# Attention over 64 jobs: the q projection in two column groups, its parts copied to the other row group

## The edit

The q projection of a job is made like the k projection: two 64-column groups, each for 512 of the 1024 queries, into one bank instead of two. After the split into high and low parts, rows 0 to 63 hold queries 0 to 511 and rows 64 to 127 hold queries 512 to 1023; four DMAs per job copy each half of each part to the other row half, as slot 1 of the tile. The score products take their query tile from slot 0 or 1. The split is done for two items (q, k) in place of three; the weights of q are held once, not doubled; the value projection no longer shares a bank with q and its wait for q's split is gone.

```diff
-        self.w_q = sb("w_q", [P, HEADS, 2, DIM // 2])
+        self.w_q = sb("w_q", [P, HEADS, DIM // 2])
...
-        for copy in range(2):
-            sp.dma_start(self.w_q[:, :, copy, :], self.g.w1_qk[0].rearrange("p (h d) -> p h d", h=HEADS)).then_inc(self.w_in, 16)
+        sp.dma_start(self.w_q[:].rearrange("p h d -> p (h d)"), self.g.w1_qk[0]).then_inc(self.w_in, 16)
...
-        q_parts = [[sb(f"q_part{n}{k}", [P, SEQ], F32R) for k in range(2)] for n in range(2)]
+        q_parts = [[sb(f"q_part{n}{k}", [P, 2, BANK], F32R) for k in range(2)] for n in range(2)]
...
+        def q_tile(J, k, c, w):
+
+            return q_parts[J % 2][k][HALVES[c], (w // 4 + c) % 2, w % 4 * P:(w % 4 + 1) * P]
...
+                def swap_halves(J):
+                    sp.wait_ge(whole_done, 2 * J + 1)
+                    sp.wait_ge(lo_done, 2 * J + 1)
+                    for part in q_parts[J % 2]:
+                        for c in range(2):
+                            sp.dma_start(part[HALVES[1 - c], 1, :].bitcast(F32), part[HALVES[c], 0, :].bitcast(F32)).then_inc(q_in[J % 2], 16)
+
+                swap_halves(0)
                 for J in range(JOBS):
                     load_output(J)
                     spread_values(J)
+                    if job(J + 1):
+                        swap_halves(J + 1)
...
                 def low(J):
-                    for n in range(3):
-                        pool.wait_ge(whole_done, 3 * J + n + 1)
+                    for n in range(2):
+                        pool.wait_ge(whole_done, 2 * J + n + 1)
...
                     if w == 0:
-                        pe.wait_ge(lo_done, 3 * (J + 1))
+                        pe.wait_ge(lo_done, 2 * (J + 1))
+                        pe.wait_ge(q_in[J % 2], 64 * (J // 2 + 1))
...
-                            mm = pe.matmul(score_bank(k, c), q_parts[J % 2][of_q][rows, w * P:(w + 1) * P],
+                            mm = pe.matmul(score_bank(k, c), q_tile(J, of_q, c, w),
...
-                    if n < 2:
-                        mm = pe.matmul(split_bank(n), w_q[:, head].rearrange("p c d -> p (c d)"),
-                                       g.hT[:, tok + n * BANK:tok + (n + 1) * BANK], start=True, stop=True)
-                    else:
-                        for c, rows in enumerate(HALVES):
-                            mm = pe.matmul(g.ps[rows, 4 + K_BANK, :], w_k[:, head, :], g.hT[:, tok + c * BANK:tok + (c + 1) * BANK],
-                                           start=True, stop=True, tile_position=(0, 64 * c))
+                    for c, rows in enumerate(HALVES):
+                        mm = pe.matmul(split_bank(n)[rows, :], (w_q, w_k)[n][:, head, :], g.hT[:, tok + c * BANK:tok + (c + 1) * BANK],
+                                       start=True, stop=True, tile_position=(0, 64 * c))
...
                         if w == 1 and job(J + 1):
                             project(J + 1, 0)
-                            project(J + 1, 1)
                         if w == 2 and job(J + 1):
                             if job(J - 2):
                                 pe.wait_ge(y_out, J - 1)
-                            project(J + 1, 2)
+                            project(J + 1, 1)
                             if J % 2:
-                                pe.wait_ge(whole_done, 3 * (J + 1) + 1)
                                 values(J + 1)
...
                         if w == 3 and job(J + 1):
-                            split(J + 1, 2)
+                            split(J + 1, 1)
...
                         if w == 1 and job(J + 1):
                             split(J + 1, 0)
-                            split(J + 1, 1)
```

More of the change, by code:

```diff
@@ L802, in prepare @@
                            pattern=[[1, SEQ + (TB - 1) * P]], channel_multiplier=-1).then_inc(self.ready, 1)
-        pool.wait_ge(self.w_in, 64)
+        pool.wait_ge(self.w_in, 48)
         pool.tensor_scalar(self.w_q[:], self.w_q[:], -0.125, None, ALU.mult).then_inc(self.ready, 1)
@@ L843, in attention1 @@
         w_out_done = sem("w_out_done")
+        q_in = [sem(f"q_in{n}") for n in range(2)]
         scores_done, min_done, probs_done, turned = sem("scores_done"), sem("min_done"), sem("probs_done"), sem("turned")
@@ L855, in job @@
             return 0 <= J < JOBS
-        Q_BANKS, K_BANK, V_BANK = (2, 3), 0, (1, 2)
+        Q_BANK, K_BANK, V_BANK = 3, 0, (1, 2)
         def split_bank(n):
-            return item_bank(Q_BANKS[n] if n < 2 else K_BANK)
+            return item_bank((Q_BANK, K_BANK)[n])
         def part_of(J, n, k):
-            return q_parts[J % 2][k][:, n * BANK:(n + 1) * BANK] if n < 2 else k_parts[J % 2][k][:]
+            return (q_parts[J % 2][k][:, 0, :], k_parts[J % 2][k][:])[n]
+        def q_tile(J, k, c, w):
+            return q_parts[J % 2][k][HALVES[c], (w // 4 + c) % 2, w % 4 * P:(w % 4 + 1) * P]
         with nc.Block() as block:
@@ L893, in low @@
                 def low(J):
-                    for n in range(3):
-                        pool.wait_ge(whole_done, 3 * J + n + 1)
-                        pool.tensor_tensor(part_of(J, n, 1), whole[(3 * J + n) % 2][:], part_of(J, n, 0).bitcast(F32), ALU.subtract)\
+                    for n in range(2):
+                        pool.wait_ge(whole_done, 2 * J + n + 1)
+                        pool.tensor_tensor(part_of(J, n, 1), whole[(2 * J + n) % 2][:], part_of(J, n, 0).bitcast(F32), ALU.subtract)\
                             .then_inc(lo_done, 1)
@@ L974, in _ @@
                 pe.wait_ge(ready, 3)
-                for n in range(3):
+                for n in range(2):
                     project(0, n)
-                pe.wait_ge(whole_done, 1)
                 values(0)
@@ L987, in _ @@
                             if J == 0:
-                                pe.wait_ge(whole_done, 3)
+                                pe.wait_ge(whole_done, 2)
                                 pe.wait_ge(v_done, 1)
@@ L1001, in _ @@
                             if job(J + 1):
-                                pe.wait_ge(whole_done, 3 * (J + 1) + 3)
+                                pe.wait_ge(whole_done, 2 * (J + 1) + 2)
                                 pe.wait_ge(v_done, (J + 1) // 2 + 1)
@@ L1052, in split @@
                 def split(J, n):
-                    m = 3 * J + n
+                    m = 2 * J + n
                     act.wait_ge(prep_mm, m + 1)
```

## The program it belongs to

```python
def _L1_attn_ref(x, Wq, Wk, Wv, Wr):
    HEADS, HEAD_DIM, EMB, B, S = 16, 64, 128, 4, 256   # the input here is (4, 1024, 128)
    SCALE, MASK_PENALTY = 1.0 / 8.0, -50.0
    q = (x @ Wq).reshape(b, s, HEADS, HEAD_DIM)
    k = (x @ Wk).reshape(b, s, HEADS, HEAD_DIM)
    v = (x @ Wv).reshape(b, s, HEADS, HEAD_DIM)
    scores = SCALE * jnp.einsum('bqhd,bkhd->bhqk', q, k)
    causal = jnp.triu(jnp.ones((s, s), dtype=x.dtype), k=1)
    scores = scores + MASK_PENALTY * causal
    attn = jax.nn.softmax(scores, axis=-1)
    out = jnp.einsum('bhqk,bkhd->bqhd', attn, v).reshape(b, s, HEADS * HEAD_DIM)
    return out @ Wr
...
h = _layernorm(x, axis=-1) * (1 + ca) + sa
x = x + ga * _L1_attn_ref(h, L1_attn_Wq, L1_attn_Wk, L1_attn_Wv, L1_attn_Wr)
```

## Where the time went without the edit

| what | value |
|---|---|
| kernel time, median of 3 | 3680.96 us (3677.3 to 3681.61) |
| the profiled execution's own time | 3692.86 us |
| its span in the profile | 3691.1 us |
| mean granted TensorE clock | 0.935 |
| TensorE busy | 3281.7 us (89%) |
| VectorE busy | 2748.0 us (74%) |
| ScalarE busy | 2094.8 us (57%) |
| GpSimd busy | 1259.3 us (34%) |

### Profiler output for the unedited kernel

The page is one execution under the profiler, slowest core; times in us unless marked ns, Lnnn a source line. Parts: engine busy times, 40 slices in busy tenths (PEclk is TensorE's granted clock), DMA queues, the critical chain, the costliest instruction groups (busy, mean ns, idle before and its releaser), DMA issues. The chain is left out here.

```text
span 3691.1 us, 89989 instructions
## 1 busy us (share of the span) xinstructions
PE 3281.7 (89%) x35144; PEld 2206.6 (60%) x35144; DVE 2748.0 (74%) x5830; ACT 2094.8 (57%) x4211; POOL 1259.3 (34%) x871
## 2 busy tenths in 40 slices
PE   5799999969997999999999999999489998698888
PEld 3455555537886565666566655655377774477763
DVE  4567777725556888888888888888578887587767
ACT  2255565543332666666666666666366665466654
POOL 0000000001000334433343334433388883587760
PEclk7689999878998999999999999999699999899999
DMA  3201000010000222222222222222100000000000
GB/s 104 97 18 27 18 24 21 10 41 1 0 0 23 51 56 56 52 51 53 57 53 51 52 56 55 51 50 56 36 1 2 0 0 30 1 2 2 2 7 23
DMA packets 315528, 119.07 MB, mean 32 GB/s; under 512 B 290595, under 2 KB 304555, under 8 KB 314476
## 3 DMA queue, kind: packets, MB, share of 16 engines
q1 hardware_dynamic: 315164, 113.97, 12.1%
HBM read 36.23 MB, written 10.53 MB: 13 GB/s over the span
## 5 line engine op out<-in xcount | busy, mean ns | idle before, releaser
L1019 DVE CUSTOM_DVE_ANT_0 ps<-ps,a_later 128x1024 f32<-128x1024 f32 x512 | 625.5, 1222 | 196.0 <-PE ps L931 195.5
L1049 ACT ACTIVATE a_probs<-ps,a_row_min 128x1024 f32<-128x1024 f32 x512 | 573.0, 1119 | 332.4 <-DVE a_row_min L1019 332.3
L1025 DVE STREAM_TRANSPOSE a_probs<-a_probs 128x1024 f32<-128x1024 f32 x512 | 635.5, 1241 | 1.7 <-ACT a_probs L1049 1.6
L931 PE MATMUL ps<-a_k_part,a_q_part 64*128 64x512 f32 x3072 | 488.7, 426 | 44.7 <-ACT a_probs L1049 44.0
L968 PE MATMUL ps<-a_probs,a_v_all 32*64 32x256 f32 x16384 | 508.8, 381 | 12.2 <-issue 10.6
L742 ACT ACTIVATE a_probs_T<-ps 128x512 f32<-128x512 f32 x576 | 312.5, 595 | 266.6 <-PE ps L596 224.1
L968 PEld LDWEIGHTS ps<-a_probs,a_v_all 32*64 32x64 f32 x16384 | 353.3, 131 | 149.2 <-issue 94.0
L896 POOL TENSOR_TENSOR a_q_part<-a_whole,a_q_part 128x512 fp32r<-128x512 f32 x128 | 161.4, 1282 | 820.3 <-ACT a_whole L1058 820.3
L931 PEld LDWEIGHTS ps<-a_k_part,a_q_part 64*128 64x128 f32 x3072 | 254.4, 186 | 269.5 <-issue 156.6
L684 DVE TENSOR_REDUCE a_maxima<-ps 128x1 f32<-128x512 f32 (+3 forms) x512 | 246.2, 502 | 135.7 <-PE ps L568 135.6
L1740 ACT ACTIVATE t_probs<-ps,t_minus_max,t_inv_norm 128x192 f32<-128x192 f32 x512 | 254.7, 507 | 68.3 <-DVE t_minus_max L1828 63.7
(11 more groups left out here) (228 smaller groups left out, 6560.4 us busy)
## 6 DMA issues: line engine op xcount, KB each, us to landing
a_v_all<-a_v_own SPq DMA_DIRECT2D x1024, 64.0 KB, 2.1
qk_dram<-pj_part SPq DMA_DIRECT2D x16, 512.0 KB, 3.5
a_q_rows<-qk_dram SPq DMA_DIRECT2D x192, 32.0 KB
a_k_rows<-qk_dram SPq DMA_DIRECT2D x192, 32.0 KB
mirrored<-bias_dram SPq DMA_DIRECT2D x2, 2048.0 KB
a_w_raw<-in_w_out SPq DMA_DIRECT2D x128, 32.0 KB, 2.2
e_w<-in_w SPq DMA_DIRECT2D x3, 1024.0 KB
x<-in_x_in SPq DMA_DIRECT2D x4, 512.0 KB, 6.3
```

What stands on the lines that cost most here:

```text
L931: mm = pe.matmul(score_bank(k, c), q_parts[J % 2][of_q][rows, w * P:(w + 1) * P], k_parts[J % 2][of_k][rows, :], start=(m == 0), stop=(m = ...
L1019: dve.tensor_tensor_reduce(out=two, in0=two, in1=later[:, at:at + SEQ], scale=1.0, scalar=3e38, op0=ALU.add, op1=ALU.min, accum_out=row_mi ...
L1025: dve.transpose(own, own).then_inc(turned, 1)
L1049: act.activation(probs[J % 2][:, w, :], two, ACT.Exp, bias=row_min[:, slot:slot + 1], scale=-1.0, accum_out=row_sum[:, J % 2, w:w + 1]).th ...
```

## A guess before measuring

TensorE, and ScalarE's k split at the first product, were taken to bound each job; 0.42 us plus 0.23 us made about 0.65 us a job, 63 jobs 41 us, the first job about 1.5 us later: 3641 us, range 3630 to 3662.

## Measured

New time over old: 0.9879, so faster.

| | before | after |
|---|---|---|
| kernel, median | 3681.28 us (3677.3 to 3700.65) | 3644.86 us (3635.65 to 3650.95) |
| ratio | | 0.9879, 95% interval 0.9846 to 0.9913 |
| span of the profiled execution | 3691.1 us | 3639.9 us |
| attention of the second layer: start of the first q projection to the start of the last job's products | 1405.9 us | 1360.0 us |
| all the rest of that span | 2285.2 us | 2279.9 us |

The kernel is faster by 32 to 57 us, about 1.2%: a small change, but its interval excludes none. The two traces differ by 51.2 us: 45.9 us of it lie in the stage that was changed, the other 5.3 us in code that the change does not touch. Over the traces of this study that untouched part took between 2266 and 2296 us, so the times of whole runs scatter by more than the jobs do: jobs of one kind agree within a few hundredths of a microsecond, and they are the sharper ruler here.

A forecast was written before the change was run, and what follows sets the result against it.

The forecast's parts named there:

- an earlier first product moves the whole job: From a job's first product to step 2 of the next, TensorE works without a real gap, so all shifts along.
- 0.65 us: Loss per job in the 64-job stage, 0.65 us and not 0.90; over 63 jobs 41 us.
- 0.42 us by the minimum: Step 2: VectorE's minimum gains only the 0.42 us for which it waited on TensorE.
- 0.23 us by ScalarE: Exponential of step 2: two of ScalarE's four passes splitting the second half of q vanish, 0.23 us more.
- TensorE's saving: Full-width q projection of 1.98 us becomes 1.08 us; TensorE reaches the scores of step 2 0.90 us earlier.
- Their slack: The four copies a job end at 1874.8, before the next job's scores at 1878.7: 3.9 us to spare.
- copies of 10.5 us: Strongest slower case: copies come 2.6 us late, a job is 1.95 us longer, kernel about 3804 us; slower 0.08.
- 1.5 us were allowed for it: The very first job gets about 1.5 us later, as its scores now wait for copies.

## Looking back

### Why the prediction was right

**Main cause.** The kernel is faster because two limits that stood 0.2 us apart in the middle of every job were moved together. Of a job's eight steps, counted from 0, step 2 has its scores behind the q projection in TensorE's queue, and its exponential behind the q split in ScalarE's. The projection held up the scores and the minimum (1.98 us, now 1.08 us); the split held up the exponential (four passes, now two), and was the later of the two. With both moved a job is 0.78 us shorter (21.33 to 20.56 us, 22.30 to 21.52 us with the value projection), 63 jobs make 48.5 us, and the first job gives 2.5 us back: 45.9 us in the traces, within the 32 to 57 us by which the whole kernel is faster. With the projection short and four passes put back a job took 21.35 us at the full clock, nothing of the gain; with two passes and the projection back at 1.94 us it took 21.07 us, 0.26 us better than before. So the parts alone are worth 0 and 0.26 us, and together 0.78. After the change VectorE is the next limit there: the minimum of step 2 starts right behind the transpose of step 1, so 0.40 of the 0.89 us by which its scores come earlier buy nothing. The wait that the value projection lost counts for nothing: jobs with it gained 0.78 us and the others 0.77 us.

**What bounds the stage.** The prediction said that TensorE and, at the first product, ScalarE's k split set the pace of a job, and that an earlier first product moves the whole job. The second half of this held: the first product (of the probabilities and values of the job before, in step 4) came 0.77 us earlier against the scores of step 1, and the job is shorter by as much, in jobs with the value projection too. It still waits for the k split. Ahead of it, at the exponential of step 2, the limit was ScalarE and not TensorE, as told two paragraphs down.

**The gain per job.** The prediction had 0.65 us, as 0.42 us by the minimum and 0.23 us by ScalarE; the same points of the trace moved by 0.49 and 0.25 us, and another 0.03 us came from the k split, whose passes took 0.59 and 0.60 us instead of 0.63 and 0.65 us. The 0.42 us was VectorE's idle time before the minimum. Where nothing is waited for, a minimum starts 0.07 us before the end of the transpose in front of it by the records (in the kernel after, 1837.97 us against 1836.80 + 1.24 = 1838.04 us), so the idle time understates what a wait costs by that much. Why the k passes got shorter stays open. With one more GpSimd subtraction beside them they stayed at 0.59 and 0.60 us, and with the two ScalarE passes put back they were 0.63 to 0.65 us again. What the traces show is what it goes with. In the kernel before they took 0.63 to 0.65 us in 61 of 64 jobs, and in each of these ScalarE went from the q split into the exponential in front of them without a gap. In the three others there was a gap (once of only 5 ns) or, in the first job, no exponential in front, and in the kernel after, where all are short, there was a gap of 0.09 us or more.

**Which engine sets the exponential of step 2.** This is the step that failed, though the sum came out. The prediction named TensorE as the limit at this point and took its 0.42 us as had in any case, with ScalarE's two passes as a small extra. Walked along the path with both engines' work cut at once the two terms do add up, and that is what was built; as a statement of what each is worth they do not. In the trace of before, the fourth pass over q ran from 1866.26 to 1866.88 us and the exponential followed at 1866.74 us by the records, while its minimum, started at 1865.21 us and 1.23 us long, was done at about 1866.5 us. ScalarE was thus the last to be ready, by about 0.2 us, and an earlier minimum alone would have moved nothing. Putting back the two passes showed it: the exponential of step 2 came 3.02 us after that of step 1, exactly the distance of before (1866.74 - 1863.72 us), in place of 2.27 us. In the Trainium skill, the page TensorEngine Tiling (Array Packing), section Performance Considerations, warns that tiling speeds up TensorE but not the evacuation of PSUM, and that after a 4x speedup the "PSUM copy may become bottleneck". The runs here show it already at two column groups and a factor of 1.83: the faster projection was worth nothing with four passes to empty the bank. Two are enough because both halves of the queries now lie in one bank.

**TensorE's saving.** 0.90 us was forecast, and the scores of step 2 came 0.89 us earlier. The page TensorE: Matmul & The Clock Gate of the Trainium skill, Part 3 on packing small matmuls, has matmuls at different tile positions run concurrently, and measures 2.38x for three column tiles. The trace agrees that they overlap: here two column groups took 1.08 us for what took 1.98 us at full width, a factor of 1.83.

**GpSimd and the copies.** The prediction had both off the path. One more subtraction of q cost a job 0.02 us; leaving the copies out moved a job by no more than 0.01 us. Their slack was forecast at 3.9 us and comes to about 3.5 us in the job looked at: the four took 3.73 us to issue and not 2.6 us, but landed in 2.5 us in the median and not 3.5 us. The smallest slack behind the first job was 2.9 us. The way in which the kernel would have been slower, copies of 10.5 us, did not come near.

**The first job.** 1.5 us were allowed for it and it lost 2.5 us. Its first scores waited 2.67 us for the copies and, as the projections ahead of them were shorter, began 1.4 us later than before (8.87 us after the first q projection began, which was at 1191.65 us; before the change 7.49 us), which is the 1.5 us forecast. What was not foreseen is that the clock fell during the wait: the next q projection took 1.97 us instead of the 1.08 us that it took with the copies left out. From the first q projection to the first evacuation of an output it took 47.8 us before, 50.3 us after, and 44.7 us with the copies left out.

**The time.** 3641 us was forecast for the likeliest case, 3644.86 us was measured, in the range of 3630 to 3662 us. That they lie so near each other is in part luck: the trace shows more than was forecast in the stage, 45.9 us against 41 - 1.5 = 39.5 us. Whole runs can't tell these two apart: the part of the kernel that no edit touched took 2266 to 2296 us from one trace to the next.

### What to carry to other kernels

Where two engines prepare the same instruction, don't add what each would save: write down when each is done, and take the later one, before and after. A faster projection was worth nothing until the passes that empty its bank were halved too. Copies between partitions by DMA are a good price for that where a job leaves them slack: here 512 KB a job, with about 3.5 us of slack, cost a job no more than 0.01 us; only the first job, where nothing hides their latency, took 5.5 us more with them than without.

### What the runs showed of the hardware that was not expected

- A wait can cost more behind its end than in it. With two more ScalarE passes TensorE idled 2.02 us in front of the scores of step 4, where it had idled 1.10 us before the change. In every fourth job the granted clock fell from 1.00 to 0.50 (2.4 to 1.2 GHz) at the end of that wait: the scores took 1.65 us instead of 0.96 us, the product behind them 2.81 us instead of 1.99 us, and the job about 1.45 us more. The other jobs with the same wait kept the clock.
- ScalarE's copies of 512 columns out of PSUM took 0.59 to 0.60 us in one arrangement of the job and 0.63 to 0.65 us in another, and the reading of the exponential's sum went from 193 ns in the mean to 208 ns with the two passes put back. A busy GpSimd was not the cause. The long ones go with ScalarE at work without a gap: before the change the k passes came 4.1 us into such a stretch, after it 1.1 us. Whether that is their cause, no run shows.
- Projecting twice into the same bank with two column groups took 1.94 us, less than twice the 1.08 us of one projection.
